# Whole K and Q projections, parameters landed before the later images, and a new order of work on three engines

## The diff under test

SyncE waits for the soon-needed parameters before it issues the loads of images 4 to 15. K of a group is one item of eight 32x32 tiles (both halves), and so is Q. The casts of the identities and of the bias selector become an item of their own, at the same place on ScalarE, and TensorE waits for it at the first scores. The warm-up has 48 matmuls instead of 50. The order of the items on TensorE, ScalarE and VectorE changes for all four groups. The diff is cut: the lists of the middle groups are reordered in the same manner.

```diff
-WARM = 50
+WARM = 48
...
             for i in range(NI):
                 sp.dma_start(par[i * C:(i + 1) * C, 0:SOON], by_image(par_d, i, 0, SOON)).then_inc(s_soon, 16)
+            sp.wait_ge(s_soon, 16 * SOON_PARTS)
             for g in range(1, G):
                 sp.dma_start(x_all[:, g * T:(g + 1) * T], images_of(x_d, g)).then_inc(s_xin[g], 16)
             sp.dma_start(par[:, SOON_ROWS:NPAR], par_d[:, SOON_ROWS:NPAR]).then_inc(s_par, 16)
...
-            def project_k(g, n):
-                pe.wait_ge(s_xh, n + 1 if g == 0 else g + 2)
-                if n == 0:
-                    after(pe, s_sub, g, NB, -1)
-                else:
-                    after(pe, s_pTc, g, NB, -1)
-                for i in range(NI):
-                    own, at = slice(i * C, (i + 1) * C), (i - n) % NI * C
-                    ins = pe.matmul(ps_kq[n][at:at + C, :], wk_n[own, own], xh[own, n * BANK:(n + 1) * BANK],
-                                    start=True, stop=True)
-                ins.then_inc(s_proj, 1)
-
-            def project_q(g, n):
-                pe.wait_ge(s_k, 2 * g + n + 1)
-                for i in range(NI):
-                    own, at = slice(i * C, (i + 1) * C), (i - n) % NI * C
-                    ins = pe.matmul(ps_kq[n][at:at + C, :], wq_n[own, own], xh[own, n * BANK:(n + 1) * BANK],
-                                    start=True, stop=True)
-                ins.then_inc(s_proj, 1)
+            def project_k(g):
+                for n in range(2):
+                    if n == 0 or g == 0:
+                        pe.wait_ge(s_xh, n + 1 if g == 0 else g + 2)
+                    if n == 0:
+                        after(pe, s_sub, g, NB, -1)
+                    else:
+                        after(pe, s_pTc, g, NB, -1)
+                    for i in range(NI):
+                        own, at = slice(i * C, (i + 1) * C), (i - n) % NI * C
+                        ins = pe.matmul(ps_kq[n][at:at + C, :], wk_n[own, own], xh[own, n * BANK:(n + 1) * BANK],
+                                        start=True, stop=True)
+                    ins.then_inc(s_proj, 1)
+
+            def project_q(g):
+                for n in range(2):
+                    pe.wait_ge(s_k, 2 * g + n + 1)
+                    for i in range(NI):
+                        own, at = slice(i * C, (i + 1) * C), (i - n) % NI * C
+                        ins = pe.matmul(ps_kq[n][at:at + C, :], wq_n[own, own], xh[own, n * BANK:(n + 1) * BANK],
+                                        start=True, stop=True)
+                    ins.then_inc(s_proj, 1)
...
                     if g == 0:
+                        pe.wait_ge(s_cast, 4)
                         pe.wait_ge(s_bias3, 1)
...
-            project_k(0, 0)
+            project_k(0)
             project_v(0, 0)
             project_v(0, 1)
-            project_k(0, 1)
-            project_q(0, 0)
-            project_q(0, 1)
-            fold_beta()
+            project_q(0)
             scores(0, 0)
             scores(0, 1)
             probs_to_keys(0, 0)
+            fold_beta()
             scores(0, 2)
             probs_to_keys(0, 1)
             scores(0, 3)
             values(0, 0)
-            project_k(1, 0)
             probs_to_keys(0, 2)
+            project_k(1)
             values(0, 1)
-            project_k(1, 1)
-            project_q(1, 0)
-            project_q(1, 1)
+            project_q(1)
+            values(0, 2)
             attn_to_channels(0, 0)
-            values(0, 2)
             probs_to_keys(0, 3, 1)
             attn_to_channels(0, 1)
             values(0, 3)
...
+            project_k(2)
             values(1, 1)
+            channel_sums(0, slice(NS, NQ))
             attn_to_channels(1, 0)
+            turn_extremes(0)
+            attn_to_channels(1, 1)
+            project_q(2)
+            spread_extremes(0)
+            transpose_x2(0, 6, 7)
...
-            act.activation(minus_b[:, :], ident, ACT.Copy, scale=-1.0)
-            act.activation(biassel[:, :], pc("biassel")[0:96, :], ACT.Copy).then_inc(s_cast, 1)
+
+            def other_casts():
+                act.activation(ident_b[:, :], ident, ACT.Copy)
+                act.activation(minus_b[:, :], ident, ACT.Copy, scale=-1.0)
+                act.activation(biassel[:, :], pc("biassel")[0:96, :], ACT.Copy).then_inc(s_cast, 1)
...
+            other_casts()
             normalise(0)
             copy_k(0, 0)
+            copy_k(0, 1)
             send_first_half()
-            copy_k(0, 1)
             copy_q(0, 0)
             copy_q(0, 1)
             exponentials(0, 0)
...
             copy_band(2, 6)
+            make_base(2)
             second_input(3)
             relu(2, 0)
-            make_base(2)
+            squares(3)
             relu(2, 1)
             taps_down(3)
-            squares(3)
             taps_right(3)
             copy_z(3)
             copy_z_all(3)
-            copy_x2T(3, 0, 1)
+            make_base(3)
             differences(3)
             copy_df(3)
+            copy_x2T(3, 0, 1)
             copy_x2T(3, 1, 2)
+            copy_x2T(3, 2, 3)
             exp_sims(3)
-            copy_x2T(3, 2, 3)
             copy_x2T(3, 3, 4)
             copy_x2T(3, 4, 5)
             copy_x2T(3, 5, 6)
@@ -1267,7 +1268,6 @@
             copy_band(3, 2)
             copy_band(3, 4)
             copy_band(3, 6)
-            make_base(3)
             relu(3, 0)
             relu(3, 1)
...
             copy_band(2, 7)
             first_residual(3, 1)
             run(norm)
             enhance(2, 0)
             enhance(2, 1)
+            run(second_scales(3))
             neighbour_products(3, 1)
             neighbour_products(3, 2)
...
             run(extremes(3))
+            run(compare(3))
             run(spread(3))
-            run(compare(3))
             run(levels(3))
             st = Steps(dve, s_sel, N_SEL, 3, N_SIM)
             weigh(st, 3)
@@ -1736,7 +1737,6 @@
             copy_band(3, 3)
             copy_band(3, 5)
             copy_band(3, 7)
-            run(second_scales(3))
             enhance(3, 0)
             enhance(3, 1)
```

More of the change, by code:

```diff
@@ L776, in _ @@
             transpose_x2(0, 1, 2)
+            transpose_x2(0, 2, 3)
             scores(1, 2)
             probs_to_keys(1, 0)
+            transpose_x2(0, 3, 4)
+            channel_sums(0, slice(0, 3))
+            probs_to_keys(1, 1)
             scores(1, 3)
-            transpose_x2(0, 2, 3)
-            probs_to_keys(1, 1)
-            transpose_x2(0, 3, 4)
+            channel_sums(0, slice(3, NS))
+            values(1, 0)
+            neighbour_rows(0)
+            probs_to_keys(1, 2)
@@ L803, in _ @@
-            ranks(0)
-            scores(2, 0)
[L805 to L809, removed]
-            scores(2, 1)
[L811 to L816, removed]
+            transpose_weights(0)
+            attn_to_channels(1, 2)
+            make_band(0, 0)
@@ L817, in _ @@
+            values(1, 3)
+            make_band(0, 1)
+            attn_to_channels(1, 3)
+            make_band(0, 2)
+            scores(2, 0)
+            make_band(0, 3)
+            scores(2, 1)
             aggregate(0, 0)
             aggregate(0, 1)
-            probs_to_keys(2, 0)
             ffn_hidden(0, 2, 0)
             scores(2, 2)
+            probs_to_keys(2, 0)
             ffn_hidden(0, 2, 1)
@@ L825, in _ @@
             probs_to_keys(2, 1)
+            channel_sums(1, slice(0, 3))
+            probs_to_keys(2, 2)
             ffn_out(0, 1)
-            project_k(3, 0)
-            channel_sums(1, slice(0, 3))
             pe.wait_ge(s_hc, 4 * 0 + 4)
             values(2, 0)
-            probs_to_keys(2, 2)
             channel_sums(1, slice(3, NS))
-            project_k(3, 1)
+            project_k(3)
+            transpose_x2(1, 0, 1)
             neighbour_rows(1)
+            values(2, 1)
             attn_to_channels(2, 0)
-            transpose_x2(1, 0, 1)
+            project_q(3)
             transpose_x2(1, 1, 2)
-            project_q(3, 0)
-            values(2, 1)
             channel_sums(1, slice(NS, NQ))
+            transpose_x2(1, 2, 3)
             project_v(3, 0)
-            transpose_x2(1, 2, 3)
+            values(2, 2)
+            turn_extremes(1)
             transpose_x2(1, 3, 4)
-            turn_extremes(1)
+            probs_to_keys(2, 3, 3)
+            transpose_x2(1, 4, 5)
+            spread_extremes(1)
             project_v(3, 1)
-            spread_extremes(1)
-            transpose_x2(1, 4, 5)
+            ranks(1)
             transpose_x2(1, 5, 6)
-            project_q(3, 1)
-            values(2, 2)
-            ranks(1)
             transpose_x2(1, 6, 7)
+            attn_to_channels(2, 1)
+            values(2, 3)
+            transpose_weights(1)
             transpose_x2(1, 7, 8)
[L854 to L857, removed]
+            scores(3, 0)
             make_band(1, 0)
-            scores(3, 0)
+            scores(3, 1)
             make_band(1, 1)
```

(130 more changed lines are left out.)

86 lines of the change are left out of this document (35 added, 51 removed).

## What the kernel has to compute

```python
def reference(x, ...):
    # _L0_conv_ref: windows of 16 pixels, 4 heads of 8 channels
    q = xr @ Wq.T + bq
    k = xr @ Wk.T + bk
    v = xr @ Wv.T + bv
    scores = jnp.einsum('bnhqd,bnhkd->bnhqk', Q, K) * scale + Bbias
    probs = jax.nn.softmax(scores, axis=-1)
    out = jnp.einsum('bnhqk,bnhkd->bnhqd', probs, V)
    ...
    # _L1_conv_ref: 3x3 neighbours
    k = jnp.clip(counts.astype(jnp.int32), None, K2)
    sim = jnp.einsum('bchw,bcjhw->bjhw', xn, pn)
    order = jnp.argsort(-sim, axis=1)
    ...
    w = jnp.exp(sim_sorted) * sel
    w = w / (w.sum(axis=1, keepdims=True) + 1e-08)
    output = jnp.einsum('bcjhw,bjhw->bchw', patches_sorted, w)
    enhanced = output + nx
    h = jax.nn.relu(jnp.einsum('bchw,oc->bohw', enhanced, w1) + b1)
    ffn = jnp.einsum('bchw,oc->bohw', h, w2) + b2
    return enhanced + ffn
    ...
    x = x + _L0_conv_ref(_gn(x), ...)
    x = x + _L1_conv_ref(_gn(x), ...)
```

## Baseline

| | |
|---|---|
| time, median of 3 | 230.73 us |
| the profiled execution's own time | 229.84 us |
| its span in the profile | 228.1 us |
| TensorE matmuls (PE) busy | 192.3 us (84%) |
| TensorE weight loads (PEld) busy | 138.2 us (61%) |
| VectorE (DVE) busy | 171.3 us (75%) |
| ScalarE (ACT) busy | 110.0 us (48%) |
| GpSimd (POOL) busy | 65.1 us (29%) |

### Its profile

One profiled execution on the slowest core, in us unless ns is written; L12 is line 12 of the kernel. 1 busy time (PEld: TensorE's weight loads), 2 busy tenths in 40 slices (PEclk: granted clock), 3 DMA queues, 4 the chain that ended last, 5 costly groups with the idle time before them and its releaser, 6 DMA issues.

```text
span 228.1 us, 9122 instructions
## 1 busy us (share of the span) xinstructions
PE 192.3 (84%) x4022; PEld 138.2 (61%) x4022; DVE 171.3 (75%) x461; ACT 110.0 (48%) x193; POOL 65.1 (29%) x68
## 2 busy tenths in 40 slices
PE   7686798899996997999998998987889739657883
PEld 5452546777674887547777894476768505546830
DVE  3535994899988487899979778989978786584652
ACT  2235556278676253394694414647532093533620
POOL 9899300036700000069300002490000068400000
PEclk9979999999999799999999999999999985988999
DMA  4915503132032023002032320020000000100002
GB/s 146 321 65 168 116 1 58 37 115 76 3 48 50 0 96 92 5 6 91 9 50 46 130 61 3 3 99 3 0 3 0 7 0 24 73 0 3 3 3 92
DMA packets 9079, 12.01 MB, mean 53 GB/s; under 512 B 1616, under 2 KB 5968, under 8 KB 9040
## 3 DMA queue, kind: packets, MB, share of 16 engines
q1 hardware_dynamic: 7952, 10.64, 16.0%
q10 hardware_dynamic: 1088, 0.79, 1.3%
HBM read 5.14 MB, written 4.19 MB: 41 GB/s over the span
## 4 chain that ended last, share of the span: by engine, by line
issue 47%; PE 17%; POOL 16%; DVE 11%; POOLq 5%; ACT 2%; DVEq 0%; ACTq 0%
PE bank L675 4%; PE bank L689 4%; PE bank L738 3%; POOL v_slots L1768 3%; POOL k_slots L1752 3%; POOL enh L1813 2%; DVE ahead L1462 2%; PE bank L598 1%; POOLq L1799 1%; POOLq L1804 1%; POOLq L1812 1%; POOL x2T L1803 1%; POOL up_d L1800 1%; PE bank L711 1%; POOL tapsel L1773 1%
## 5 line engine op out<-in xcount | busy, mean ns | idle before, releaser
L1798 POOL TENSOR_TENSOR x2T<-x2p 128x512 f32<-128x512 f32 x4 | 5.4, 1350 | 118.9 <-ACT x2p L1036 118.9
L1428 DVE TENSOR_TENSOR planes<-x2p 128x1088 f32<-128x1088 f32 x16 | 24.3, 1566 | 1.4 <-ACT x2p L1036 1.4
L1092 ACT ACTIVATE x2T<-bank 102x512 f32<-102x512 f32 x32 | 18.2, 595 | 11.9 <-PE bank L647 11.9
L689 PE MATMUL bank<-planes,x2T 102*32 102x32 f32 x1024 | 16.6, 235 | 5.7 <-issue 4.8
L675 PE MATMUL bank<-wT,tapsel 36*102 36x128 f32 x256 | 18.6, 279 | 1.5 <-issue 0.8
L647 PE MATMUL bank<-par,x2p 128*102 128x128 f32 x128 | 18.6, 283 | 1.2 <-DVE x_all L1566 0.6
L689 PEld LDWEIGHTS bank<-planes,x2T 102*32 102x32 f32 x1024 | 15.3, 126 | 6.7 <-issue 5.4
L538 PE MATMUL bank<-k_slots,q_half 128*32 128x128 f32 x512 | 18.1, 285 | 0.0
L1103 ACT ACTIVATE planes<-bank 102x512 f32<-102x512 f32 x16 | 9.6, 598 | 17.7 <-PE bank L675 17.7
L675 PEld LDWEIGHTS bank<-wT,tapsel 36*102 36x102 f32 x256 | 15.6, 164 | 3.8 <-issue 2.2
L565 PE MATMUL bank<-v_slots,probsT 128*32 128x128 f32 x512 | 17.3, 275 | 0.6 <-DMA v_slots<-v_mem 0.4
(11 more groups left out here) (160 smaller groups left out, 397.2 us busy)
## 6 DMA issues: line engine op xcount, KB each, us to landing
v_mem<-v_sb SPq DMA_DIRECT2D x4, 512.0 KB, 3.2
v_slots<-v_mem SPq DMA_DIRECT2D x28, 64.0 KB, 2.5
x_all<-in_x SPq DMA_DIRECT2D x3, 512.0 KB, 7.6
out<-x_all SPq DMA_DIRECT2D x3, 512.0 KB, 2.9
k_slots<-k_sb SPq DMA_DIRECT2D x18, 64.0 KB, 2.4
k_slots<-k_sb SPq DMA_DIRECT2D x24, 32.0 KB, 2.0
out<-x_all SPq DMA_DIRECT2D x2, 256.0 KB, 2.0
par<-in_par SPq DMA_DIRECT2D x1, 337.0 KB
```

What stands on the lines that cost most here:

```text
L689: ins = pe.matmul(ps_agg[n][i * C:(i + 1) * C, r * W:(r + 1) * W], x2T[0:REACH, at:at + C], band_v[0:REACH, row // R8, row % R8, i, :], st ...
L1092: act.activation(x2T[0:REACH, b * BANK:(b + 1) * BANK], ps_xT[b % 2][0:REACH, :], ACT.Copy) \
L1428: dve.tensor_tensor(plane(q), x2p[:, PW:PW + ROWS], x2p[:, PW + shift:PW + shift + ROWS], ALU.mult) \
```

## Measured

Run time went up by 0.83%.

The changed kernel takes 231.14 us against 229.12 us of the kernel before (medians of 20 runs each; the 230.73 us ahead of the change was the median of three). The ratio of the two is 1.0083, with a 95% interval of 1.0052 to 1.0115: slower by 0.8%, within 1% of no change. Single executions of one kernel fall into a faster and a slower state, so every ratio here compares the faster ones alone and is not the quotient of the medians; the profiled executions of two later runs, with the late parameters moved and with 48 warm-up matmuls in the kernel before, were slow ones. The profiled execution took 230.57 us (229.84 before), its span is 228.8 us (228.1 before).

What follows compares the result with a forecast made beforehand. TensorE was taken to set the pace over most of the span, with waiting before the first scores and a serial chain from 182 us; 230.7 - 3.1 (start) - 1 (middle) - 0.8 (end) = 225.8 us, range 221.5 to 229.5 us.

Steps and rivals of the forecast that it cites:

- The parameters would land near 6.4 us once no images shared the DMA engines: At the start: with SyncE waiting for them first, the soon-needed parameters land near 6.4 us, estimated from image-half landing times.
- The warm-up did not shrink either: At the start on TensorE: 48 instead of 50 warm-up matmuls, 8.18 us in all, end at about 9.1 us.
- Later images would bring no new wait: At the start: images arrive near 14 us, but VectorE reads the last two groups only at 17 to 19 us.
- The middle would gain 1 us: TensorE's short waits, 3.8 and 5.8 us in two stretches, partly closed by whole K and Q items and new order.
- Moving the base of group 2 would take 0.8 us off the end: At the end: 1.23 us base runs during ScalarE's wait for enhanced rows, not between ReLU pairs; about 0.8 us saved.
- 3.1: At the start: K begins at about 9.1 us instead of 12.27, saving 3.1 us that travels through the TensorE-bound middle.
- The rival that had been named: New interleaving puts late-input items first in three groups; TensorE stalls some 2 us each, about 232 us; slower chance 0.08.

## Looking back

### Why the prediction was wrong

It said 225.8 us, 2% faster; the time was 231.14 us, 0.8% slower. The main cause of the measured outcome is the wait of SyncE ahead of the images of groups 1 to 3: with it the ratio to the kernel before is 1.0083 (1.0052 to 1.0115), with it taken out 1.0007 (0.9966 to 1.0048), and put alone into the kernel before it gives 1.0156 (1.0022 to 1.029). In the traces taking it out brought x2 of group 0 (ScalarE's output of the second norm, the first mark of a group's second block) forward by 1.34 us, the same mark of the other three groups by 1.33, 1.47 and 1.18 us, and shortened the span by 1.2 us.

1. *The parameters would land near 6.4 us once no images shared the DMA engines: this step failed.* They landed at 8.7 us, against 9.8 before. They were nearly alone from 4 to 8.5 us and moved 44 GB/s with a DMA share of 0.13, two engines of sixteen. The landing times of the image halves (3.4 and 3.6 us for 256 KB) were taken for a load of another form. A load of a whole image half has 128 rows in one block; each parameter load takes two blocks of 16 rows from different places. Given as single blocks of 16 rows, half of them issued by ScalarE and the last by 3.5 us instead of 4.0, they landed at 6.5 us, and K started at 9.81 us instead of 11.16, as the warm-up matmuls ended. The Trainium skill, page "DMA: Bandwidth & Descriptors", section "Why a DMA increments its semaphore by 16 and not by 1", says that the number of DMA engines a transfer is spread over is the largest number up to 16 that divides the outermost dimension of both sides. For an outermost dimension of 2 (here the two blocks) that is two engines; the trace's share of 0.13 agrees, and so does the earlier landing with an outermost dimension of 16. The warm-up did not shrink either: 48 matmuls took 8.20 us and ended at 9.46 us, not at 9.1, where 50 had taken 8.18 us. That cost nothing here, as K was later still.

2. *Later images would bring no new wait: this step failed, and it is where the wait costs.* The forecast looked only at who reads the images. It did not ask what else follows them in SyncE's list: the other parameters, four more of the slow loads, were now issued at 10.5 to 13.1 us instead of 6 to 8.7, just ahead of the transfers that spread the first half of K into its slots. The last of these transfers landed 7.0 us after its issue, against 4.0 at most before, and the first scores started at 22.31 us instead of 21.25, though K was 1.1 us earlier. With the four loads moved behind the K transfers, these landed in at most 3.4 us and the first scores started at 18.62 us. Those loads were then late for the work that needs them, so that kernel gained nothing.

3. *The clock was not in the sum.* TensorE stood idle for 6.48 us before the first scores, and its granted clock fell to 0.50 (1.2 GHz), back at 1.00 only at about 26 us. From the first scores to x2 of group 0 it took 27.31 us, against 25.50 us before and 25.58 us in a run that filled the idle time with 44 constant matmuls. That is 1.8 us more than before, and more than the scores' own delay of 1.06 us; together they are the 2.87 us by which group 0 was late. The Trainium skill, page "TensorE: Matmul & The Clock Gate", section "What's actually happening", has the array at the lower of two clocks by default, and only activity releases it; the trace agrees, 1.00 before the idle time, 0.50 at its end. The wait is enough for this cost (put alone into the kernel before, 27.10 us from 22.51 to 49.61), but the new order of the start has it without the wait too: with the wait out, that way still took 27.16 us (21.12 to 48.28) and the first 32 score matmuls 1.83 us instead of 1.08, and with the orders alone (50 warm-up matmuls in place of 48) the first 32 took 1.26 and the next 32 1.94; with the old order and 48 they took 1.08 each. In the two kernels with the new order and no wait TensorE stands idle between Q and the scores, where the kernel before has a few matmuls that fold a parameter, beta, into a bias. Which of the moved items does it was not tried alone. The clock was low a second time, near the end: 0.66 from 175 to 182 us, against 1.00 before. In the four traces where it was low there, the way from x2 of group 2 to that of group 3 took 43.5 to 46.4 us (43.54 in the changed kernel); in the six where it stayed at 1.00, 41.9 to 42.5 us. So it cost the changed kernel 1.0 to 1.7 us of that stretch. Two of the four have the wait of SyncE and two do not, so the wait alone does not decide it; what does is open.

4. *The middle would gain 1 us: the traces show a gain, but not the one counted.* The forecast counted on less idle time of TensorE; in the stretches that it looked at (48 to 97 and 140 to 182 us) that is 3.9 and 6.0 us, as good as before (3.8 and 5.8). Between the x2 of group 0 and that of group 3 the profiled execution gained 2.24 us (133.20 us against 135.44). With the clock at 1.00 near the end, this way took 131.5 to 133.0 us in the new order (three traces, the one with the filler apart, which took 135.76) and 132.7 and 135.4 us in the old one. Two things lie in it. In all three traces of the old order TensorE waits at 73 to 76 us for the K slots of group 2, 1.83 us in the kernel before; no trace of the new order has that wait there. And in the old order x2 of group 1 came at 95.9 to 96.8 us though that of group 0 came anywhere from 46.8 to 50.2 us: most of a late start was made up there. In the new order the same way took 44.0 to 44.4 us in six traces, so what the start loses or wins is passed on. By the times, the orders alone, whole start included, gave a ratio of 0.995 (0.9898 to 1.0002), a gain not clear of noise.

5. *Moving the base of group 2 would take 0.8 us off the end: this step failed.* The output products start 4.98 us after x2 of group 3 in both kernels. The second ReLU pair waits for the hidden products, which themselves wait for the first pair, and the base had filled that wait at no cost. The row that showed the base between the pairs did not show that the pair behind it was ready to run.

The sum had 3.1 + 1 + 0.8 us of gain. The trace has a loss of 2.87 us at the start, a gain of 2.24 us in the middle and 0.1 us of loss at the end: 0.7 us, the difference of the two spans (228.8 and 228.1 us). The medians differ by 2.0 us; single executions scatter by more than a microsecond, and what the profiled pair does not show of these 2.0 us stays open. The rival that had been named, stalls of 2 us a group by the new interleaving and a time of about 232 us, comes near the time by luck: TensorE's idle time in the middle hardly changed, and with the interleaving alone the kernel was not slower.

### What to carry to other kernels

Before a load is moved ahead of others, read how fast it goes when it is alone: a DMA share of 0.13 is what two engines of sixteen give, and then its form is to be changed, not its place (as blocks of 16 rows the loads landed 2.2 us earlier than in the old form, with the same wait to keep them alone, and 1.7 us earlier even without it). That alone does not make the kernel faster: with it the times were level with the kernel before (ratios 0.9988 and 0.9973, both within noise). A wait in an issuing engine's list delays everything behind it, so follow the list down to the next transfer that the critical path needs, here the first K slots. And an idle stretch of TensorE at the start is charged twice, once as the delay of the work behind it and once as that work's lower clock (1.06 and 1.8 us here).

### What was not expected of the hardware

A transfer of 32 KB that landed in 2.0 to 4.0 us before took 7.0 us when issued just after the slow parameter loads, although the DMA engines as a whole had room (shares of 0.80 to 0.35 from 16 to 22 us). And with 44 constant matmuls more on TensorE near 16 us there was a second halt in a dense group of small matmuls at 94 us: 3.7 us without a recorded wait instead of 1.26 us, in a kernel whose time was 233.88 us although its start had become faster. The clock was low near 175 us in four of ten traces, with TensorE busy just ahead of it as in the kernel before (4.89 of 6 us from 164 to 170 us, against 4.87). The traces show the halts and the low clock and not their cause.
